# Attention and FFN layer: the last subtraction of the FFN weight rounding on GpSimd instead of VectorE

### Which function is being tuned?

```python
xn = layernorm(x)                                  # x: 4 x 512 x 256, float32
x = x + attention(xn, Wq, Wk, Wv, Wo, q_norm_w, k_norm_w) + ffn(xn, w_gating, w_linear)

def attention(xn, ...):                            # 32 query heads, 4 key/value heads, head size 128
    q, k, v = xn @ Wq, xn @ Wk, xn @ Wv            # float32
    q, k = rope(rms_norm(q, q_norm_w)), rope(rms_norm(k, k_norm_w))
    attn = softmax(causal(q @ k.T / sqrt(128)))
    return (attn @ v) @ Wo

def _qdot(x, w, out_dtype=BF16):
    return jnp.dot(x.astype(E4M3), w.astype(E4M3), preferred_element_type=out_dtype)

def ffn(x, w_gating, w_linear):                    # 2 x 256 x 1024 and 1024 x 256, float32
    activations = gelu(_qdot(x, w_gating[0])) * _qdot(x, w_gating[1])
    return _qdot(activations, w_linear)
```

### What does the change do?

`wf_round` is gone from VectorE's body. Its subtraction, with the same operands and the same target, is issued by GpSimd in `wf_add`, right behind the addition that it needs. VectorE's `wf_exponent`, which writes the power tile anew, now waits for the subtraction of two pieces before.

```diff
--- before.py
+++ after.py
@@ -940,6 +940,8 @@
                     dve.tensor_tensor(lo[:, rest], bank[:, rest], hi[:, rest].bitcast(F32), ALU.subtract).then_inc(slot_lo, 1)
 
             def wf_exponent(i):
+                if i >= 2:
+                    dve.wait_ge(wf_done, i - 1)
                 if i < 2:
                     dve.wait_ge(wv_lo_done, CC)
                 dve.wait_ge(wf_in[i % 2], 16 * (i // 2 + 1))
@@ -950,10 +952,6 @@
                 dve.wait_ge(wf_chain, 2 * i + 1)
                 dve.tensor_scalar(w_pow[:, i % 2], w_pow[:, i % 2], E4M3_MIN_NORMAL, 1.5 * 2.0 ** 20, ALU.max,
                                   ALU.mult).then_inc(wf_chain, 1)
-
-            def wf_round(i):
-                dve.wait_ge(wf_sum, i + 1)
-                dve.tensor_tensor(wf_target(i), w_stage[:, i % 2], w_pow[:, i % 2], ALU.subtract).then_inc(wf_done, 1)
 
             def act_first(b, hc, part):
                 n = FC * b + hc
@@ -1017,10 +1015,6 @@
             def wf_magic_at(t):
                 if t in wf_at:
                     wf_magic(wf_at[t])
-
-            def wf_round_at(t):
-                if t in wf_at:
-                    wf_round(wf_at[t])
 
             def act_first_at(t, part):
                 g = gate_at(t)
@@ -1083,7 +1077,6 @@
 
             def body(t):
                 masked_min(t, 1)
-                wf_round_at(t - 1)
                 pT_low(t - 2, 3)
                 act_first_at(t - 3, 1)
                 act_second_at(t - 4, 2)
@@ -1458,6 +1451,8 @@
             def wf_add(i):
                 pool.wait_ge(wf_chain, 2 * i + 2)
                 pool.tensor_tensor(w_stage[:, i % 2], w_stage[:, i % 2], w_pow[:, i % 2], ALU.add).then_inc(wf_sum, 1)
+                pool.wait_ge(wf_sum, i + 1)
+                pool.tensor_tensor(wf_target(i), w_stage[:, i % 2], w_pow[:, i % 2], ALU.subtract).then_inc(wf_done, 1)
 
             def gate_argument(b, hc):
                 n = FC * b + hc
```

### Where does the old version spend its time?

How to read it: one execution, slowest core, us unless ns; L and a number is a source line. 1 busy time by engine, 2 the same in 40 slices (tenths; PEclk the granted TensorE clock), 3 DMA queues, 4 the chain that set the end, 5 groups by cost and what they waited for, 6 DMA issues and landing times.

```text
span 1179.5 us, 27065 instructions
## 1 busy us (share of the span) xinstructions
PE 1137.4 (96%) x7456; PEld 1015.8 (86%) x7456; DVE 1010.4 (86%) x2814; ACT 938.4 (80%) x3398; POOL 739.8 (63%) x938
## 2 busy tenths in 40 slices
PE   5789999999999999999999999999999999999997
PEld 4568888898888899999888899999988888988896
DVE  4899988878999978787899997888689999899983
ACT  5677888878888878977888887887788887788873
POOL 4788877767776645654666664665566665565641
PEclk9899999999999999999999999999999999999999
DMA  3663434544232142443322142253422213222111
GB/s 114 204 219 124 173 120 147 179 126 148 91 106 93 63 153 69 146 138 108 109 73 99 31 140 82 91 156 105 126 72 79 93 63 99 90 64 72 42 39 36
DMA packets 79361, 126.27 MB, mean 107 GB/s; under 512 B 5840, under 2 KB 49872, under 8 KB 74352
## 3 DMA queue, kind: packets, MB, share of 16 engines
q1 hardware_dynamic: 78176, 122.31, 31.8%
q10 hardware_dynamic: 816, 1.57, 0.4%
q0 software_dynamic: 224, 0.66, 0.3%
HBM read 87.82 MB, written 36.70 MB: 106 GB/s over the span
## 4 chain that ended last, share of the span: by engine, by line
PE 82%; DVE 10%; issue 3%; ACT 3%; DMA 1%; POOL 0%; DVEq 0%; SPq 0%; ACTq 0%
PE bank_t L677 10%; PE bank_o L548 6%; PE bank_o L546 6%; PE bank_o L547 6%; PE bank_q L546 5%; PE bank_s L546 5%; PE bank_s L548 5%; PE bank_s L547 5%; PE bank_q L548 5%; PE bank_q L547 5%; PE bank_y L714 5%; PE bank_y L716 4%; PE bank_y L715 4%; PE bank_q L635 4%; PE bank_o L594 2%
## 5 line engine op out<-in xcount | busy, mean ns | idle before, releaser
L1456 POOL TENSOR_SCALAR probs<-probs,inv_sum 128x256 f32<-128x256 f32 (+3 forms) x512 | 285.1, 567 | 224.4 <-DVE inv_sum L889 224.3
L880 DVE CUSTOM_DVE_ANT_0 probs<-bank_s,maskf,q_scale 128x256 f32<-128x256 f32 (+3 forms) x512 | 277.5, 542 | 30.0 <-PE bank_s L659 29.0
L896 DVE TENSOR_TENSOR pT_lo<-bank_t,pT_hi 128x384 fp32r<-128x384 f32 (+2 forms) x512 | 231.6, 453 | 74.8 <-ACT pT_hi L1253 74.6
L1238 ACT ACTIVATE probs<-probs,exp_bias 128x256 f32<-128x256 f32 (+3 forms) x512 | 284.1, 559 | 5.0 <-DVE exp_bias L880 4.1
L1253 ACT ACTIVATE pT_hi<-bank_t 128x384 fp32r<-128x384 f32 (+2 forms) x512 | 208.8, 408 | 56.8 <-PE bank_t L677 56.7
L677 PE MATMUL bank_t<-idf,probs 128*128 128x128 f32 x1280 | 223.3, 273 | 3.6 <-POOL probs L1456 1.8
L1439 POOL TENSOR_TENSOR rope_a<-rope_a,rope_b 128x512 f32<-128x512 f32 x128 | 164.8, 1288 | 52.8 <-DVE rope_b L815 52.4
L1426 POOL TENSOR_TENSOR q_scale<-q_meansq,neg_half 128x4 f32<-128x4 f32 x128 | 131.0, 1023 | 64.8 <-DVE q_meansq L845 63.7
L714 PE MATMUL bank_y<-wo_sb,oT_hi 128*128 128x256 f32 x512 | 158.7, 310 | 4.0 <-DVE oT_lo L903 3.7
L677 PEld LDWEIGHTS bank_t<-idf,probs 128*128 128x128 f32 x1280 | 154.1, 140 | 7.2 <-issue 4.0
L546 PE MATMUL bank_s<-kt_ring,q_hi 128*128 128x256 f32 (+2 forms) x384 | 150.5, 392 | 1.3 <-DVE exp_bias L880 1.2
(11 more groups left out here) (212 smaller groups left out, 2917.2 us busy)
## 6 DMA issues: line engine op xcount, KB each, us to landing
wq_sb<-wq_split SPq DMA_DIRECT2D x24, 1024.0 KB, 5.2
wo_sb<-wo_split SPq DMA_DIRECT2D x96, 256.0 KB, 2.7
wq_split<-wq_sb SPq DMA_DIRECT2D x8, 1024.0 KB, 5.7
wo_split<-wo_sb SPq DMA_DIRECT2D x32, 256.0 KB, 2.2
kt_ring<-kt_split SPq DMA_DIRECT2D x15, 512.0 KB, 3.4
wkv<-wkv_split SPq DMA_DIRECT2D x6, 1024.0 KB, 5.9
v_cur<-v_split SPq DMA_DIRECT2D x15, 384.0 KB, 2.9
wo_raw<-in_wo SPq DMA_DIRECT2D x32, 128.0 KB, 2.5
```

Source lines behind the costliest of these rows:

```text
L880: dve.tensor_tensor_reduce(probs[:, r, tri(i)], bank_s[i % 2][:, 0:w], maskf[:, S - w:S], scale=q_scale[:, q % 2, i, n % 4:n % 4 + 1], sca ...
L896: dve.tensor_tensor(p_blocks(pT_lo, r, i, w), bank_t[i % 2][:, 0:w * P].rearrange("p (j t) -> p j t", t=P), p_blocks(pT_hi, r, i, w).bitca ...
L1238: act.activation(p, p, ACT.Exp, bias=exp_bias[:, n % 2, i:i + 1], scale=-1.0, accum_out=row_sum[:, n % 2, i:i + 1]).then_inc(exp_done[i], 1)
L1456: pool.tensor_scalar(p, p, inv_sum[:, n % 2, i:i + 1], 1.0, ALU.mult, ALU.mult).then_inc(probs_ready[i], 1)
```

### How fast was the old version?

| what | before |
|---|---|
| time, median of 3 | 1180.57 us (1180.23 to 1181.68) |
| profiled execution: its time, its span | 1181.34 us, 1179.5 us |
| TensorE (PE) busy | 1137.4 us, 96% |
| VectorE (DVE) busy | 1010.4 us, 86% |
| ScalarE (ACT) busy | 938.4 us, 80% |
| GpSimd (POOL) busy | 739.8 us, 63% |
| TensorE clock granted | 0.995 of full speed |

### Did it help?

Run time stayed within half a per cent, up by 0.30%.

| what | before | after |
|---|---|---|
| time, median of 13 runs each, on the same chip | 1180.38 us (1179.81 to 1182.11) | 1184.15 us (1183.79 to 1184.53) |
| ratio, 95% interval | | 1.0030 [1.0021, 1.0038] |
| profiled execution: its time, its span | 1181.34 us, 1179.5 us | 1184.53 us, 1182.7 us |
| VectorE (DVE) busy | 1010.4 us | 1000.9 us |
| GpSimd (POOL) busy | 739.8 us | 750.7 us |

What follows compares the result with a forecast made beforehand. VectorE was taken to pace the first twelve of 128 head steps, GpSimd to pace them afterwards. Up to 4 us gained, less 1 us of queue and about 0.3 us of waits per step, gave 1181.0 us, range 1177.6 to 1184.8.

Steps and rivals of the forecast that it cites:

- the way to slower: First twelve head steps: GpSimd's subtraction delays the rope addition, 1.29 us into 0.62 us of slack, half given back: 1184.5 us.
- The prize on VectorE: 62 to 158 us: TensorE idles 5.52 us against 1.48 us in the next stretch, so relieving VectorE gains about 4 us.
- The subtraction takes 1.29 us on GpSimd: Each of twelve moved subtractions was estimated to take as long as the addition beside it, together 15.5 us.
- overfull queue: GpSimd in the first twelve steps: more work than the stretch holds, costing 1 us.
- 0.3 us of waits in each of twelve steps: Loss on GpSimd in the first twelve head steps, about 0.3 us per step, added to the overfull queue.
- 82.74 + 14.2 = 96.9 us: 62 to 158 us: GpSimd's busy time plus eleven moved subtractions exceeds 96.00 us, making GpSimd the new pacer.
- The queue is fullest in the steps that also split wq: GpSimd's load was said to peak in steps that also split a piece of wq, 1.30 us more.
- The earlier VectorE gives back about half: First twelve steps: VectorE delivering earlier recovers about half of the 8 us lost by the delayed rope addition.
- The wait added on VectorE: Should cost nothing, because the existing load order already keeps the stage and power buffers apart.
- the third of the three cases: Whole kernel slower by over 0.2%, chance 0.30.

### Why was the prediction right in range and wrong in size?

The main cause of the measured outcome is GpSimd's twelve new instructions, 1.29 us each, which cost about twice what VectorE's relief gains. TensorE's waits for GpSimd in the first twelve steps grew from 1.6 to 8.0 us. Without the twelve instructions, and with VectorE relieved all the same, the kernel took 1177.06 us, 0.33% less than before; with them 1184.15 us, 0.30% more. They cost 0.63%, 7.4 us, against 3.9 us gained on VectorE. Of the 7.4 us about 3.0 us hang on the place, directly ahead of the probabilities that TensorE waits for: with the same instructions, but the subtraction behind three of the four scalings and the rope addition, and ahead of the wo split, the kernel took 1181.15 us, ratio 1.0005 [0.9996, 1.0014]. The rest, about 4.5 us, stayed in the best place that was tried; how they reach TensorE was not isolated.

The forecast was a sum of a gain and a loss that nearly cancel. Its gain was right in size, its loss too small. That the time fell into the range is owed to the range's upper end, which reached just past the 1184.5 us of the way to slower that the prediction named, and that way met the time partly by luck.

Point by point:

- *The prize on VectorE is about 4 us, however much it is relieved.* Right in size: with VectorE relieved and nothing added to GpSimd the kernel took 1177.06 us, 3.9 us less, although 19.9 us of VectorE's instructions went. The reason is not borne out. The prize was read from TensorE's idle time, 5.52 us in the busy stretch less 1.48 us in the next, as if that difference would be won back. In the twelve steps TensorE was idle for 7.1 us before and still for 6.6 us with VectorE relieved, while the steps became 3.6 us shorter. The agreement of 4 and 3.9 us is partly luck.
- *The subtraction takes 1.29 us on GpSimd, as the addition does.* Right: medians of 1.292 and 1.294 us.
- *About 1 us of overfull queue and 0.3 us of waits in each of twelve steps are lost on GpSimd, 4.6 us in all.* This is the term that was mis-sized: 7.4 us were measured. The sum took the load alone for the limit and gave the place of the subtraction nothing, which is worth 3.0 us.
- *82.74 + 14.2 = 96.9 us of GpSimd work exceed the 96 us of the stretch.* Wrong for the stretch as a whole. GpSimd was busy 90.08 us there after the change, and from 53 to 162 us it still had idle waits: 3.7 us for the magic number and 3.1 us for the mean square, which had been 6.1 and 6.5 us and closed in part, as the prediction had allowed. It was full only in places, such as from 64.01 to 76.74 us. The sum added fixed durations, but the scaling of three blocks (128x384) became shorter, 0.59 instead of 1.02 us in each of the twelve steps, 5.3 us in all, once VectorE no longer ran its subtraction at the time. The rows before the change could have shown it: VectorE's subtraction ran from 73.91 to 75.61 us, and the scaling that started at 75.04 us took 1.02 us, against 0.59 us for the same scaling at 164.2 us, where there is no subtraction.
- *The queue is fullest in the steps that also split wq.* True of the work, not of the loss. With only the six subtractions of steps without a split moved, the kernel took 1183.89 us, ratio 1.0021, and with only the other six 1183.30 us, ratio 1.0021 again.
- *The strongest way to slower is the rope addition, 1.29 us into 0.62 us of slack: 1184.5 us.* The time came out so, the reason only in part, so the closeness is luck. The prediction counted 8 us of waits for the rope addition. TensorE waited 2.0 us for it, at most 0.2 us at a time, and 6.0 us for the probabilities, which the prediction had not followed although the subtraction stands directly ahead of them. When the subtraction was put behind these and ahead of the rope addition, the rope wait became 6.5 us and the time stayed, 1183.95 us. The slack of the rope addition is as short as was said, about 0.6 us in ten of the twelve steps. That of the probabilities was longer in ten of them, as in this step of the kernel before, where they were ready at 73.82 us and TensorE took them at 74.87 us:

```profile
72.99 0.83 POOL L1456 TENSOR_SCALAR probs<-probs,inv_sum 128x256 f32<-128x256 f32 x2
74.87 0.27 PE L677 MATMUL bank_t<-idf,probs 128*128 128x128 f32 x1
```

  But TensorE comes to the probabilities first, and in two of the steps it had waited for them already: in one of these the wait was 0.64 us before and 1.98 us after.
- *The earlier VectorE gives back about half.* Near: 3.9 of 7.4 us. VectorE's own instructions became longer in turn, see the last section.
- *The wait added on VectorE costs nothing.* Right as far as the trace shows: before the instruction behind this wait VectorE sat idle once, for 0.3 us, and for a load.

So the chances, 0.25 faster, 0.45 the same and 0.30 slower, put weight on the cancelling of two terms of which one had been read from a measured idle time, while the larger part of the other, 0.3 us of waits in each step, was read from no row. The measured 0.30% falls into the third of the three cases.

### What carries over to other kernels?

An instruction moved to an engine with spare time has to be placed by what stands behind it in that engine's fixed order, and by the first consumer of that: here the same twelve instructions cost 3.0 us more ahead of the probabilities than behind everything that TensorE needs of GpSimd in the step. Past the first consumer alone is not enough: behind the probabilities but ahead of the rope addition nothing was won. What a relief wins is not the work taken away: 3.9 us for 19.9 us here. That TensorE's idle time bounds it fits the number in this case, but the rows do not show that this idle time is what was won. Behind the last consumer is not the same as last in the list: there the subtraction stood behind a wait of the engine itself and the kernel took 1186.73 us, the slowest of the places tried. And even in the best place the added work cost 4.5 us.

### What did the runs show of the hardware?

VectorE and GpSimd slowed each other in this kernel when both worked on tiles in SBUF (the on-chip memory), and in the steps looked at the one that started later paid. VectorE's subtraction of two SBUF tiles of 128x512 took 1.69 us beside GpSimd. In each of the twelve steps it started 0.11 to 0.23 us behind the start of GpSimd's rope addition and ended 0.55 us behind its end, and the scaling that GpSimd started while the subtraction ran ended 0.45 us behind the subtraction. Another subtraction, 128x512 with both inputs in SBUF but another output type, took 0.68 us near 10 us, before GpSimd had its rope and probabilities to do (there it was only taking a power of four columns):

```profile
L1041 DVE TENSOR_TENSOR wkv<-w_stage,wkv x2: 684/685/686, 9.9 to 10.5; 128x512 fp32r<-128x512 f32 x2
```

After the change small instructions of VectorE took over the role. In this timeline of VectorE after (start and duration in us), the power of the weights (the tile w_pow) and a mean square of four columns run while GpSimd splits wq, from 69.89 to 71.36 us:

```profile
69.44 0.79 DVE L948 TENSOR_SCALAR w_pow<-w_stage 128x512 uint32<-128x512 uint32 x1
70.15 1.25 DVE L845 TENSOR_SCALAR q_meansq<-q_sumsq 128x4 f32<-128x4 f32 x1
```

The mean square started behind the wq split, ended with it and took 1.25 us instead of 0.16 us; four of the thirteen in the stretch did so. The wq split, which had started while the power ran, took 1.47 us instead of 1.27 us. Summed by groups over the whole kernel, VectorE's mean squares grew by 3.9 us, its powers by 1.7 us and its centring by 1.0 us, so at least a third of the 19.9 us came back. VectorE's busy time fell by only 9.5 us; the rest of the difference is not broken down here. The Trainium skill says, in "GPSIMD Engine Reference", section "Key points", that GpSimd shares its SBUF interfaces with VectorE and contends with VectorE instructions that have two SBUF inputs or run in a 2-port mode. For two SBUF inputs the trace agrees, with 1.69 against 0.68 us; in which mode the mean square ran no run shows. The same page, section "Engine selection", puts a two-input elementwise operation on GpSimd at about twice the time on VectorE; 1.29 against 0.68 us here, but only while VectorE has the tiles to itself.

TensorE's granted clock fell behind a stall. Stretches of the kernel after (length, busy time of PE, PEld, DVE, ACT and POOL, clock, DMA share, GB/s):

```profile
66.00:68.00 2.00, 0.51 (x3) 0.47 (x4) 1.11 (x5) 2.00 (x12) 2.00 (x4) 1.00 0.61 234
68.00:70.00 2.00, 1.78 (x10) 1.34 (x8) 1.44 (x4) 1.11 (x6) 2.00 (x4) 0.68 0.37 119
70.00:72.00 2.00, 1.88 (x8) 1.38 (x6) 2.00 (x4) 1.54 (x5) 2.00 (x2) 0.50 0.60 231
72.00:78.00 6.00, 5.50 (x30) 4.47 (x30) 5.14 (x16) 5.02 (x20) 5.88 (x8) 0.99 0.90 288
```

TensorE was busy 0.51 of 2 us, and then ran in part and from 70 to 72 us wholly at half speed, 1.2 GHz, before it was back at 2.4 GHz. Before the change the stretch from 67 to 70 us had a clock of 1.00. In this case it hardly counts: from 64 to 76.8 us the chain of work that ended last runs through GpSimd, which was busy nearly all the time (5.88 of the last 6 us and all of the 6 us before). And the fastest kernel, the one without the subtractions, shows such a fall too: clock 0.77, 0.50 and 0.87 in the three stretches of 2 us from 66 to 72 us.
